# Identity products on TensorE at its waits in a four-layer cross-attention and mixture kernel

## What was changed

A helper issues `times` products of the identity with itself, four copies side by side (128x128 by 128x512, float32), into a bank that nobody reads. It is called at fixed places: before the first transposes of stages that begin with a norm (in two of them after the first reloaded rows have come), after the last product of several stages, between the parts of routing (choice, counts, expert numbers, table), behind the finished table ahead of the first gathered rows, and in loops that wait for evacuations.

```diff
--- before.py
+++ after.py
@@ -67,6 +67,11 @@
         if name not in self.arrivals:
             self.arrivals[name] = [self.lasting_semaphore(f"{name}_in"), 0]
         return self.arrivals[name]
+
+    def keep_busy(self, pe, bank, times):
+
+        for _ in range(times):
+            pe.matmul(self.ps[:, bank, :], self.ident[:], self.ident[:].unsqueeze(1).broadcast_to([P, 4, P]), start=True, stop=True)
 
     def store_stream(self, sp, stream, g):
 
@@ -213,6 +218,9 @@
         if dstT is not None:
             @block.tensor
             def _(pe):
+                if arrivals is not None:
+                    pe.wait_ge(arrivals[0], 16 * core.reloads)
+                    core.keep_busy(pe, 7, 11)
                 for g in range(NCH):
                     pe.wait_ge(tile_normed, 4 * g + 4)
                     for k in range(KD):
@@ -481,6 +489,7 @@
                                        core.xnT[:, k, b * SEQ + c * CH:b * SEQ + (c + 1) * CH], start=(k == 0), stop=(k == KD - 1))
                 mm.then_inc(s_mm, 1)
             pe.wait_ge(wT_sb, KD)
+            core.keep_busy(pe, 6, 4)
             for b in range(BATCH):
                 pe.wait_ge(exp_done, b + 1)
                 pe.wait_ge(v_ready, b + 1)
@@ -489,6 +498,7 @@
                     if n >= 4:
                         pe.wait_ge(y_sb, n - 3)
                     pe.matmul(ps[:, 4 + n % 4, 0:D], ET[:, b, t * P:(t + 1) * P], vo[:, b, :], start=True, stop=True).then_inc(y_mm, 1)
+            core.keep_busy(pe, 0, 12)
 
         @block.scalar
         def _(act):
@@ -704,6 +714,7 @@
 
         @block.tensor
         def _(pe):
+            core.keep_busy(pe, 7, 4)
             for g in range(NCH):
                 pe.wait_ge(tile_normed, 4 * g + 4)
                 for k in range(KD):
@@ -711,6 +722,7 @@
                         mm = pe.transpose(ps[:, 2 * g + k, j * P:(j + 1) * P], xn[:, 4 * g + j, k * P:(k + 1) * P], core.ident[:])
                     mm.then_inc(xT_mm, 1)
             pe.wait_ge(xT_sb, KD * NCH)
+            core.keep_busy(pe, 4, 12)
             for n in range(FB * NCH):
                 c, f = n // FB, n % FB
                 if f == 0:
@@ -722,6 +734,7 @@
                         mm = pe.matmul(ps[:, n % 4, :], quant.w_in[:, k, f * P:(f + 1) * P], part[:, k, c * CH:(c + 1) * CH],
                                        start=(k == 0 and i == 0), stop=(k == KD - 1 and i == 1))
                 mm.then_inc(h_mm, 1)
+            core.keep_busy(pe, 4, 8)
             for t in range(NT):
                 pe.wait_ge(hq_done, t + 1)
                 if t >= 4:
@@ -1189,6 +1202,9 @@
                     mm = pe.matmul(ps[:, 7, 0:D], oT[:, t % 2, k, :], w["wo"][:, k, :], start=(k == 0), stop=(k == KD - 1))
                 mm.then_inc(y_mm, 1)
 
+            if arrivals is not None:
+                pe.wait_ge(arrivals[0], 16 * core.reloads)
+            core.keep_busy(pe, 7, 11 if arrivals is not None else 5)
             turn_tokens(0)
             w.wait(pe)
             for k2 in range(KD):
@@ -1310,6 +1326,7 @@
                 if t % PER == PER - 1:
                     mm.then_inc(s_mm, 1)
             inputs.wait(pe)
+            core.keep_busy(pe, 7, 14)
             pe.wait_ge(exp_done, NT)
             for g in range(NT // 4):
                 for j in range(4):
@@ -1322,6 +1339,7 @@
                 elif t >= 4:
                     pe.wait_ge(share_sb, 3 * (t // 4) - 2 + t % 4)
                 pe.matmul(ps[:, t % 4, 0:D], pT[:, t, :], ctx_sb[:, t // 8, :], start=True, stop=True).then_inc(y_mm, 1)
+            core.keep_busy(pe, 7, 6)
 
         @block.scalar
         def _(act):
@@ -1497,6 +1515,7 @@
                     mm = pe.transpose(ps[:, T_BANK + k, 0:P], leaving[:, t % 4, k * P:(k + 1) * P], core.ident[:])
                 mm.then_inc(left_mm, 1)
 
+            core.keep_busy(pe, 0, 8)
             enter(0)
             enter(1)
             w.wait(pe)
@@ -1511,6 +1530,7 @@
                     pe.wait_ge(entry_dve, NCH)
                 second(c)
             for t in range(NT - 4, NT):
+                core.keep_busy(pe, 0, 2 * (NT - 1 - t))
                 leave(t)
 
         @block.scalar
@@ -1730,7 +1750,7 @@
         block = core.stage(ctx)
 
         R_BANK, H_BANK, Y_BANK, RANK_BANK, TABLE_BANK = (0, 7), (1, 3), (5, 6), 5, 6
-        GATE_BANK, TURNED_BANK, WHERE_BANK, COLUMN_AT = 0, 2, 7, CH // 2
+        GATE_BANK, TURNED_BANK, WHERE_BANK, SPARE_BANK, COLUMN_AT = 0, 2, 7, 4, CH // 2
         DVE_TURNS = ((2, 1), (3, 1))
         turns_before = lambda g, own: sum(((c, k) in DVE_TURNS) == own for c in range(g + 1) for k in range(KD))
         STORED = 16 * (NCH + 1)
@@ -1855,6 +1875,7 @@
 
         @block.tensor
         def _(pe):
+            core.keep_busy(pe, 7, 3)
             for g in range(NCH):
                 pe.wait_ge(tile_normed, 4 * g + 4)
                 for k in range(KD):
@@ -1874,6 +1895,7 @@
             for j in range(4):
                 mm = pe.transpose(ps[:, TURNED_BANK, j * P:(j + 1) * P], turned[:, j * P:(j + 1) * P], core.ident[:])
             mm.then_inc(logits_mm, 1)
+            core.keep_busy(pe, SPARE_BANK, 7)
             pe.wait_ge(made, 2)
             pe.wait_ge(chosen_done, 1)
             counts = ps[:, RANK_BANK, 0:(NT + 1) * EXPERTS]
@@ -1882,11 +1904,13 @@
                 mm = pe.matmul(counts[:, (t + 1) * EXPERTS:], ones_b[:], chosen[:, t, :].unsqueeze(1).broadcast_to([P, NT - t, EXPERTS]),
                                start=False, stop=(t == NT - 1))
             mm.then_inc(rank_mm, 1)
+            core.keep_busy(pe, SPARE_BANK, 4)
             pe.wait_ge(ends_known, 2)
             mm = pe.matmul(ps[0:1, WHERE_BANK, 0:S + 2], route.unit[0:EXPERTS - 1], reached, start=True, stop=True)
             if local:
                 mm = pe.matmul(ps[0:1, WHERE_BANK, COLUMN_AT:COLUMN_AT + S + 2], room_of[0:EXPERTS - 1], reached, start=True, stop=True)
             mm.then_inc(where_mm, 1)
+            core.keep_busy(pe, SPARE_BANK, 7)
             pe.wait_ge(parts_done, 1)
             for g in range(G):
                 pe.wait_ge(lanes_done, g + 1)
@@ -1932,6 +1956,7 @@
             last_pair = pe.value_load(last_pair_sb[:], min_val=0, max_val=S // 2 - 1)
             pe.sem_inc(rT_mm, 2)
             pe.sem_inc(h_mm, 3)
+            core.keep_busy(pe, SPARE_BANK, 14)
 
             transpose_rows(0, 0, 0)
             first(0, 0)
@@ -2271,6 +2296,7 @@
                 for n in range(NQ):
                     j, c = n // NCH, n % NCH
                     if n >= 4:
+                        core.keep_busy(pe, 7, 2)
                         pe.wait_ge(rest_done, n - 3)
                     if n >= K0 + 4:
                         pe.wait_ge(k_sb, n - K0 - 3)
@@ -2518,6 +2544,7 @@
                         mm = pe.transpose(ps[:, bank["o", s, 0], j * P:(j + 1) * P], oT_sb_[:, j * P:(j + 1) * P], core.ident[:])
                     mm.then_inc(on_mm, 1)
 
+                core.keep_busy(pe, 6, 5)
                 for c in range(NA):
                     first_pass(pe, 0, c)
                 for c in range(4):
```

## The computation

```python
x = x + _L0_xattn_ref(_layernorm(x), ctx, ctx, ...)     # one wide head, softmax over the queries
x = x + _L0_ffn_ref(_layernorm(x), ...)                 # weights in 8 bits, activations in 16
x = x + _L1_xattn_ref(_layernorm(x), ctx, bias, ...)    # 16 heads, its own feed-forward between two norms
x = x + _L1_ffn_ref(_layernorm(x), ...)                 # self-attention, then 8 experts, top 2
x = x + _L2_xattn_ref(_layernorm(x), ctx, ctx, mask)    # no projections
x = x + _L2_ffn_ref(_layernorm(x), ...)                 # 8 experts, those with a sigmoid over 0.5
x = x + _L3_xattn_ref(_layernorm(x), ctx, ctx, mask, ...)  # 16 heads
x = x + _L3_ffn_ref(_layernorm(x), ...)                 # 8 experts, top 1
return x
```

## Baseline

| | us |
|---|---|
| median of 3 runs (lowest, highest) | 2239.44 (2237.99, 2240.28) |
| the profiled execution | 2239.42 |
| its span in the trace | 2237.6 |
| TensorE busy | 1950.7 (87%) |
| VectorE busy | 1042.4 (47%) |
| ScalarE busy | 934.9 (42%) |
| GpSimd busy | 745.6 (33%) |
| mean granted TensorE clock, share of full speed | 0.935 |

### One profiled run, no edit

The page is one execution under the profiler, slowest core; times in us unless marked ns, Lnnn a source line. Parts: engine busy times, 40 slices in busy tenths (PEclk is TensorE's granted clock), DMA queues, the critical chain, the costliest instruction groups (busy, mean ns, idle before and its releaser), DMA issues. The chain is left out here.

```text
span 2237.6 us, 38879 instructions
## 1 busy us (share of the span) xinstructions
PE 1950.7 (87%) x12250; PEld 1417.0 (63%) x12254; DVE 1042.4 (47%) x2418; ACT 934.9 (42%) x1930; POOL 745.6 (33%) x806
## 2 busy tenths in 40 slices
PE   6699989854999999958999945999999999696898
PEld 5476656522223233248999944999999999364797
DVE  6885834634778778262222246222222222586221
ACT  2413642123777777713333322333333333264232
POOL 0123963403000000033444334233434343584343
PEclk9699999986999999979999976999999999798899
DMA  5004300023111111074222229322222222205621
GB/s 162 20 1 139 111 1 1 18 75 110 40 37 41 51 38 38 1 257 149 34 34 36 31 56 321 93 35 34 34 36 34 35 34 33 69 21 184 203 33 27
DMA packets 124554, 151.40 MB, mean 68 GB/s; under 512 B 27210, under 2 KB 104875, under 8 KB 124315
## 3 DMA queue, kind: packets, MB, share of 16 engines
q1 hardware_dynamic: 93677, 117.61, 16.4%
q0 software_dynamic: 24288, 31.81, 8.9%
q10 hardware_dynamic: 6480, 0.59, 0.2%
HBM read 114.35 MB, written 37.36 MB: 68 GB/s over the span
## 5 line engine op out<-in xcount | busy, mean ns | idle before, releaser
L1912 PE MATMUL banks<-m_rowsT,x_normT 128*128 128x128 f32 x4032 | 478.7, 278 | 4.8 <-DVE m_rowsT L2098 2.4
L1912 PEld LDWEIGHTS banks<-m_rowsT,x_normT 128*128 128x128 f32 x4032 | 468.1, 194 | 22.0 <-issue 4.9
L1921 PE MATMUL banks<-m_w,m_hT 128*128 x2016 | 456.8, 380 | 0.0
L1921 PEld LDWEIGHTS banks<-m_w,m_hT 128*128 128x128 f32 x2016 | 373.2, 190 | 47.0 <-issue 0.2
L2149 ACT ACTIVATE m_hT<-banks,m_bias 128x128 f32<-128x128 f32 x848 | 242.4, 368 | 259.6 <-PE banks L1912 258.9
L2595 ACT ACTIVATE sh_pT<-banks 128x1024 f32<-128x1024 f32 x256 | 250.8, 1023 | 27.0 <-PE banks L2554 26.9
L2098 DVE COPY m_rowsT<-banks 128x256 f32<-128x256 f32 x88 | 37.4, 425 | 443.5 <-PE banks L1903 443.5
L2619 DVE TENSOR_REDUCE sh_mhalf<-banks 128x1 f32<-128x512 f32 x308 | 194.3, 684 | 36.5 <-PE banks L2503 36.5
L1831 POOL DMA_INDIRECT scratch_acc<-m_y,m_row_ids x106 | 169.5, 1599 | 121.6 <-issue 62.2
L2159 ACT ACTIVATE m_y<-banks,m_weight 128x256 f32<-128x256 f32 x126 | 59.7, 474 | 357.2 <-PE banks L1924 291.9
L2083 DVE TENSOR_SCALAR x_normT<-m_w 128x2048 f32 x129 | 158.3, 1227 | 69.9 <-issue 66.1
(11 more groups left out here) (401 smaller groups left out, 2698.2 us busy)
## 6 DMA issues: line engine op xcount, KB each, us to landing
m_w<-L_W SPq DMA_DIRECT2D x32, 1024.0 KB, 10.1
m_w<-L1f_W SPq DMA_DIRECT2D x16, 1024.0 KB, 10.0
a_bt<-bias SPq DMA_DIRECT2D x16, 616.0 KB, 3.9
scratch_parts<-sp_part SPq DMA_DIRECT2D x48, 128.0 KB, 1.9
sh_ks<-scratch_parts SPq DMA_DIRECT2D x96, 64.0 KB, 2.2
scratch_rows<-x_norm SPq DMA_DIRECT2D x12, 512.0 KB, 9.9
sh_qs<-scratch_parts SPq DMA_DIRECT2D x90, 64.0 KB, 2.3
scratch_acc<-x_resid SPq DMA_DIRECT2D x8, 512.0 KB, 3.2
```

Of the source, the lines that this page charges most:

```text
L1912: mm = pe.matmul(ps[:, H_BANK[u] + f // 4, f % 4 * P:(f % 4 + 1) * P], w1_tile[:, u, k, f * P:(f + 1) * P], rowsT[:, u, k, :], start=(k == ...
L1921: mm = pe.matmul(ps[:, Y_BANK[u], 0:D], hT[:, u, f, :], w2_sb[:, bass.ds(e, 1), f, :], start=(f == 0), stop=(f == FB - 1 and not biased))
```

## Forecast, written ahead of the run

The prediction took TensorE to bound the kernel, deciding by whether products fit its waits. First attention and feed-forward 7, routing 7 and remaining stages 4 summed to 18 us slower: 2257 us, range 2220 to 2286.

## Measured

Change in run time: +1.7%.

The changed kernel took 2279.84 us (median of 4 runs, 2276.72 to 2282.43); the kernel before took 2239.86 (4 runs). The ratio is 1.0174, 95% interval 1.0158 to 1.0189: 40 us slower.

What follows compares the result with a forecast made beforehand.

Steps and rivals of the forecast that it cites:

- The price of a product: Each 128x512 float32 product: 0.90 us at the full clock, dearer at half clock; about 247 in all, 222 us at best.
- First attention and the feed-forward behind it: Attention's end and feed-forward: products outlast waits and hold the stage's barrier, the clock gives some back; about 7 us slower.
- Routing: Three routed layers: products outlast waits of 4.43 and 11.16 us; 2 to 3 us lost per layer, 7 in all.
- as other waits hide a part: Routed layers: 2 to 4 us late per place counted as only 2 to 3 per layer, because other waits hide some.
- The remaining stages: Two more stage ends 3 us late each, plain attention 3 late; together 9, less 5 for slack.
- The slack of 5 us: Remaining stages: 5 us taken off their 9 us of loss for slack that the forecaster couldn't see.
- the rest about nothing: Remaining stages: products outside two stage ends and the plain attention were to cost about nothing.
- The way to the other side: Stage ends: barrier doesn't wait for unread products, only the clock's gain of some 20 us stays: 2219 us; faster 0.27.

## Review

### Why the prediction was right in its direction and wrong in its size

The main cause of the 40 us is lateness: the rows of products were longer than the waits they stood in, so TensorE began its real work after the operand was there, and only the faster clock behind the row made some of that up. Read place by place in the trace, work behind the products began some 78 us late in sum, and some 37 came back. With the same products at the same places at half width the kernel took 2241.2 us, level with the kernel before, against 2279.84 at full width.

- **The price of a product**, read from four products of that size in 3.60 us and put at 0.90 us: right. The 28 records of fourteen products take 12.2 us in a run at the full clock, 0.88 us each; all of them took 232.2 us, where "222 at best" was said. Rows that began at the lower clock were dearer, as was said without a price: five products took 6.89 us ahead of the self-attention's first scores, where the granted clock was 0.50 up to 559 us and 1.00 from 562 on.
- **First attention and the feed-forward behind it**, forecast at 7 us of loss: right, 7.0 measured at the end of the stretch, and the parts that were named too. The attention's last products fell from 12.02 to 7.07 us; the barrier, in which all engines wait at a stage's end, held VectorE for 10.15 us; the twelve products in a wait of 7.34 us made the next products 4.3 us later (9.6 behind instead of 5.3), of which 2.4 came back. A row that the forecast didn't name, eight products in a wait of 4.61 us, cost 2.1 us and got them back.
- **Routing**, forecast at 2 to 3 us per layer and 7 in all, "as other waits hide a part": wrong, and the largest miss. Measured from the gate's logits to the loop: 5.2, 10.2 and 4.1 us, 19.5 in all; without those rows the kernel took 2258.9 us, 20.9 less than with all. Two steps failed. No other wait hid anything: in the first layer the four rows put the first tile 7.4 us late, and only the 2.2 that its faster products gave came back. And the first layer's waits were taken for all three. There the choice is waited for 4.43 us; in the second layer, which chooses by one comparison, it is 1.20 us, and behind the same seven products the count of the chosen tokens began 4.8 us late. Its gathered rows were waited for 8.68 us, not 11.16, and fourteen products took 14.37.
- **The remaining stages**, forecast at 9 us less 5 for slack: wrong by 10. They added 14.1 us. The places that were named came out: the fourteen products in the plain attention began the next work 3.9 us late, and the six at the two stage ends, with three more before the next transposes, 3.2 and 2.1. The slack of 5 us was assumed and not read, and "the rest about nothing" failed too. Five products ahead of the self-attention's first scores cost 5.6 us before any came back: TensorE's wait there is 9.31 us long in the kernel before, but the program has the products behind a first semaphore, which GpSimd's fill of a tile gave 8.14 us into it, so little of the wait was left for 6.9 us of products. Rows ahead of the second and of the last attention made their first work 4.4 and 4.0 us late.
- **The way to the other side**, a barrier that doesn't wait for products that nobody reads, with 2219 us as the outcome: refuted. The products at the end of the first attention ended at 76.37 us and the next stage began at 76.6. Without the three rows behind a stage's last work the kernel took 2264.24 us, 15.6 less.

So the sum came to 18 us where 40 were measured, and two terms make the difference: 12.5 us from routing and 10 from the remaining stages. The stated range, 2220 to 2286, was wide enough to hold the time all the same.

That the clock is worth having was right. The first tile of the first routed layer took 5.75 us behind a wait of 11.16 us for its rows, and 3.84 behind products. The Trainium skill, page "TensorE: Matmul & The Clock Gate", section "HAM oscillation — how this bites in real kernels", describes bursts that each start at the low clock because a DMA wait stands before them; the trace agrees, with these numbers. With each row cut to its wait (149 products instead of 247) the kernel took 2224.06 us, 0.9% under the kernel before.

### What to carry to other kernels

A row of filler has two ends that must both fit: longer than what is left of the wait, it delays the work by the difference; shorter, the clock can be down again when the work comes or soon after it starts (rows that ended 2.34 and 1.35 us short did that here). So size it from the trace of each place, in microseconds of the product's own price (all of its records, not the mean of one), counted from the moment the filler is released and not from where the idle time begins, and again for each variant of a shared function. Behind the last work of a stage that ends in a barrier, leave no more than ends while the other engines still work: twelve products held VectorE for 10.15 us, while three behind the plain attention, in the kernel with rows cut to their waits, ended at 1345.23 us, before VectorE's last work ended at 1345.71.

### What the runs showed of the hardware

Transposes alone brought the clock up. In the kernel before, TensorE was idle for 20.8 us until 1316.70 and then ran only transposes (issued as `transpose`, one record each) until 1322.1:

```profile
1316.70 5.38 PE L220 MATMUL banks<-ident,x_norm 128*128 128x128 f32 x32 [20.81 <-DVE x_norm L187]
1323.23 7.34 PE L1308 MATMUL banks<-ctxT_sb,x_normT 128*128 128x77 f32 x64 [1.16 <-PEq L139]
```

Busy times by stretches of 3 us there (the first number behind the length is TensorE's, the clock the column before the last two):

```profile
1316.00:1319.00 3.00, 2.30 (x11) 2.31 (x12) 3.00 (x10) 0.59 (x1) 0.00 (x0) 0.50 0.00 0
1319.00:1322.00 3.00, 3.00 (x23) 2.84 (x21) 3.00 (x8) 1.50 (x3) 0.00 (x0) 0.81 0.00 0
1322.00:1325.00 3.00, 1.84 (x17) 1.80 (x17) 1.16 (x3) 1.54 (x2) 0.00 (x0) 1.00 0.05 3
```

The Trainium skill, page "TensorE: Matmul & The Clock Gate", section "Part 4: PE-mode transpose", says that the full clock doesn't engage for its transpose mode. Here it did, and the measurement decides.

A clock once up isn't kept by the next stage as such. With products of half width (256 columns) at the same places, the products brought it up ahead of those same transposes, which then ran in four short groups with gaps of 0.74, 0.20, 0.20 and 0.20 us ahead of them; behind a further gap of 1.56 us the clock fell, and the next 64 records took 13.05 us where the kernel before needs 7.34. The row of the 64 records in the half-width kernel, and busy times there by stretches of 3 us:

```profile
1319.99 13.05 PE L1324 MATMUL banks<-ctxT_sb,x_normT 128*128 128x77 f32 x64 [1.56 <-PEq L144]
...
1318.00:1321.00 3.00, 1.44 (x13) 1.23 (x12) 1.91 (x4) 1.63 (x2) 0.00 (x0) 0.99 0.01 0
1321.00:1324.00 3.00, 3.00 (x16) 3.00 (x16) 0.00 (x0) 0.24 (x1) 0.00 (x0) 0.50 0.56 121
```

The gaps between the groups weren't needed for it. The kernel with rows cut to their waits ran the 32 transposes without one, in 3.66 us at a granted clock of 1.00; behind a gap of 1.51 us the same 64 records took 12.81 us, with the clock at 0.50 from 1315 on. In the changed kernel, behind products at full width, the gap was 1.05 us, the clock stayed at 1.00, and they took 7.34.
